# First attention: ranks and penalties of the threshold on GpSimd, ties counted in the second unit, maxima turned at the head of the last unit

### What is the reference?

```python
# L = 256, U = min(L, int(5 * log(L))) = 27, 16 heads of width 8
scores = jnp.einsum('bhqd,bhkd->bhqk', Q, K) / math.sqrt(D)
thresh = jax.lax.top_k(scores, U)[0][..., -1:]
scores = jnp.where(scores < thresh, -jnp.inf, scores)
attn = jax.nn.softmax(scores, axis=-1)
context = jnp.einsum('bhqk,bhkd->bhqd', attn, V)
...
x = x + attn0(layernorm(x)); x = x + experts(layernorm(x))     # 16 experts, top 1, capacity 160
x = x + attn1(layernorm(x)); x = x + mlp(layernorm(x))         # rotary attention; 128-512-128
```

### What does the change do?

GpSimd computes the ranks (rank_lists) and the penalties (find_short) instead of VectorE; the constant SEQ - 8 of the first rank goes into the constants of need, and find_short subtracts and then turns what is negative into the penalty. VectorE counts ties in unit 1 of the following group's step instead of unit 3, and adds the penalties and chooses the threshold around list_second of unit 3. turn_peaks goes ahead of the rebuilds of unit 3, and a chunk's four scatters are issued in four successive steps.

```diff
-        need = sb("need", [P, CANDS])
+        need = sb("need", [P, 2, CANDS])
...
+            def rank_lists(h, p):
+
+                it = 2 * h + p
+                pool.wait_ge(ties_done, it + 1)
+                pool.wait_ge(signs_done[1], JH * it + JH)
+                nc.gpsimd.tensor_tensor(rank[:], ties[:], side[:, p], ALU.subtract).then_inc(rank_step, 1)
+                pool.wait_ge(rank_step, 4 * it + 1)
+                nc.gpsimd.tensor_tensor(rank[:, :, 1], rank[:, :, 1], rank[:, :, 0], ALU.subtract).then_inc(rank_step, 1)
+
+            def find_short(h, p):
+
+                it = 2 * h + p
+                if since(h, p, 1):
+                    pool.wait_ge(cand_done, it)
+                nc.gpsimd.tensor_tensor(short[:, :, 0:8], rank[:, :, 0:1].to_broadcast([P, UT, 8]),
+                                        need[:, 0, 0:8].unsqueeze(1).to_broadcast([P, UT, 8]), ALU.subtract).then_inc(rank_step, 1)
+                pool.wait_ge(rank_step, 4 * it + 2)
+                nc.gpsimd.tensor_tensor(short[:, :, 8:CANDS], rank[:, :, 1:2].to_broadcast([P, UT, CANDS - 8]),
+                                        need[:, 1, 0:CANDS - 8].unsqueeze(1).to_broadcast([P, UT, CANDS - 8]), ALU.subtract).then_inc(rank_step, 1)
+                pool.wait_ge(rank_step, 4 * it + 4)
+                nc.gpsimd.tensor_scalar(short[:], short[:], 0.0, -OUT_OF_REACH, ALU.is_lt, ALU.mult).then_inc(short_done, 1)
...
-            def scatter(c):
-
-                if c == 0:
+            def scatter(c, n):
+
+                if c == 0 and n == 0:
                     pool.wait_ge(zeroed, 16)
                 pool.wait_ge(slots_ready, c + 1)
-                for t in range(c * CH, (c + 1) * CH):
-                    pool.indirect_dma_start(dispatched[:, :], bass.IndirectOffsetOnAxis(slot_idx[:, t:t + 1], 0),
-                                            xn_all[:, t, :], None).then_inc(scattered, 16)
+                t = c * CH + n
+                pool.indirect_dma_start(dispatched[:, :], bass.IndirectOffsetOnAxis(slot_idx[:, t:t + 1], 0),
+                                        xn_all[:, t, :], None).then_inc(scattered, 16)
...
                         split_peaks(0, *k)
+                    if live(k[0]):
+                        rank_lists(*k)
+                        find_short(*k)
                     if live(s[0]):
                         stage_v(0, 2 * s[0] + s[1])
 
-                for it in range(ITERS + 3):
+                for it in range(ITERS + 6):
                     if it - 1 in OUT_AT:
                         rstd(1, OUT_AT[it - 1])
                     step(it // 2, it % 2)
                     if it - 6 in OUT_AT:
                         route_slots(OUT_AT[it - 6])
-                        scatter(OUT_AT[it - 6])
+                    for n in range(CH):
+                        if it - 6 - n in OUT_AT:
+                            scatter(OUT_AT[it - 6 - n], n)
...
                             turned_scores(0, *s, j)
+                        if j == 3 and live(k[0]):
+                            turn_peaks(0, *k)
                         if live(first_list[0]):
                             rebuild(0, *first_list)
                         if j == 1 and live(t[0]):
@@ -1111,9 +1142,6 @@
                             if live(k[0]):
                                 pe.wait_ge(pkT_saved[0], 2 * k[0] + k[1])
                             sum_values(0, *v)
-                        if j == 3 and live(k[0]):
-                            turn_peaks(0, *k)
...
             def count_ties(h, p):
 
                 it = 2 * h + p
+                dve.wait_ge(second_done, JH * it + JH)
+                nc.vector.tensor_tensor(same[:], lists(p)[:, :, 0:2, :], lists(p)[:, :, 0:2, 7:8].to_broadcast([P, UT, 2, 8]), ALU.is_equal)\
+                    .then_inc(same_done, 1)
+
+            def sum_ties(h, p):
+
+                dve.wait_ge(same_done, 2 * h + p + 1)
+                nc.vector.tensor_reduce(ties[:], same[:], AX_X, ALU.add).then_inc(ties_done, 1)
+
+            def leave_short(h, p):
+
+                it = 2 * h + p
                 dve.wait_ge(last_done, JH * it + JH)
-                nc.vector.tensor_tensor(same[:], lists(p)[:, :, 0:2, :], lists(p)[:, :, 0:2, 7:8].to_broadcast([P, UT, 2, 8]), ALU.is_equal)\
-                    .then_inc(thr_step, 1)
-
-            def sum_ties(h, p):
-
-                dve.wait_ge(thr_step, 6 * (2 * h + p) + 1)
-                nc.vector.tensor_reduce(ties[:], same[:], AX_X, ALU.add).then_inc(thr_step, 1)
-
-            def rank_lists(h, p):
-
-                it = 2 * h + p
-                dve.wait_ge(thr_step, 6 * it + 2)
-                nc.vector.scalar_tensor_tensor(out=rank[:].rearrange("p u r -> p (u r)"), in0=ties[:].rearrange("p u r -> p (u r)"), scalar=float(SEQ - 8),
-                                               in1=side[:, p].rearrange("p u r -> p (u r)"), op0=ALU.add, op1=ALU.subtract).then_inc(thr_step, 1)
-
-            def rank_second(h, p):
-
-                dve.wait_ge(thr_step, 6 * (2 * h + p) + 3)
-                nc.vector.tensor_tensor(rank[:, :, 1], rank[:, :, 1], rank[:, :, 0], ALU.subtract).then_inc(thr_step, 1)
-
-            def find_short(h, p):
-
-                dve.wait_ge(thr_step, 6 * (2 * h + p) + 4)
-                nc.vector.tensor_tensor(short[:, :, 0:8], rank[:, :, 0:1].to_broadcast([P, UT, 8]),
-                                        need[:, 0:8].unsqueeze(1).to_broadcast([P, UT, 8]), ALU.is_lt)
-                nc.vector.tensor_tensor(short[:, :, 8:CANDS], rank[:, :, 1:2].to_broadcast([P, UT, CANDS - 8]),
-                                        need[:, 0:CANDS - 8].unsqueeze(1).to_broadcast([P, UT, CANDS - 8]), ALU.is_lt).then_inc(thr_step, 1)
-
-            def leave_short(h, p):
-
-                dve.wait_ge(thr_step, 6 * (2 * h + p) + 5)
-                nc.vector.scalar_tensor_tensor(out=cand[:], in0=short[:], scalar=-OUT_OF_REACH, in1=top[:, p, :, 7:KEEP],
-                                               op0=ALU.mult, op1=ALU.add).then_inc(thr_step, 1)
+                dve.wait_ge(short_done, it + 1)
+                nc.vector.tensor_tensor(cand[:], short[:], top[:, p, :, 7:KEEP], ALU.add).then_inc(cand_done, 1)
 
             def choose(h, p):
 
                 it = 2 * h + p
                 if since(h, p, 2):
                     dve.wait_ge(masked, JH * (it - 1))
-                dve.wait_ge(thr_step, 6 * it + 6)
+                dve.wait_ge(cand_done, it + 1)
                 nc.vector.tensor_reduce(thr[:, p], cand[:], AX_X, ALU.max).then_inc(thr_done, 1)
 
             def max_half(h, p, hp):
@@ -1406,37 +1415,29 @@
                     if placed is not None and j < 2:
                         route_place(placed, j)
                     if count:
-                        count_ties(*k)
+                        leave_short(*k)
                     if j == 2 and live(t[0]):
                         reciprocals(0, 2 * t[0] + t[1])
                     if live(second_list[0]):
                         list_second(*second_list)
+                    if count:
+                        choose(*k)
                     if picked is not None:
                         route_pick(picked, 2 * j + 1)
-                    if count:
-                        sum_ties(*k)
                     if j == 2 and live(t[0]):
                         contexts(0, 2 * t[0] + t[1])
                     if leave:
                         list_third(*last_lists)
-                    if count:
-                        rank_lists(*k)
+                    if j == 1 and live(k[0]):
+                        count_ties(*k)
                     if leave:
                         leave_third(*last_lists, 0)
-                    if count:
-                        rank_second(*k)
+                    if j == 1 and live(k[0]):
+                        sum_ties(*k)
                     if leave:
                         leave_third(*last_lists, 1)
-                    if count:
-                        find_short(*k)
-                    if leave:
                         list_last(*last_lists, 0)
-                    if count:
-                        leave_short(*k)
-                    if leave:
                         list_last(*last_lists, 1)
-                    if count:
-                        choose(*k)
...
             for i in range(CANDS):
-                nc.vector.memset(need[:, i:i + 1], float(TOPU - i))
+                nc.vector.memset(need[:, 1, i:i + 1], float(TOPU - i))
+                if i < 8:
+                    nc.vector.memset(need[:, 0, i:i + 1], float(TOPU - i - (SEQ - 8)))
```

More of the change, by code:

```diff
@@ L181, in build @@
         third_read, last_done = sem("third_read"), sem("last_done")
-        thr_step, thr_done = sem("thr_step"), sem("thr_done")
+        same_done, ties_done, rank_step, short_done = sem("same_done"), sem("ties_done"), sem("rank_step"), sem("short_done")
+        cand_done, thr_done = sem("cand_done"), sem("thr_done")
```

(3 more changed lines are left out.)

### What does the profiler show before the change?

The page is one execution under the profiler, slowest core; times in us unless marked ns, Lnnn a source line. Parts: engine busy times, 40 slices in busy tenths (PEclk is TensorE's granted clock), DMA queues, the critical chain, the costliest instruction groups (busy, mean ns, idle before and its releaser), DMA issues.

```text
span 919.1 us, 16528 instructions
## 1 busy us (share of the span) xinstructions
PE 660.5 (72%) x4761; PEld 390.3 (42%) x4808; DVE 726.9 (79%) x2431; ACT 583.0 (63%) x1693; POOL 431.8 (47%) x739
## 2 busy tenths in 40 slices
PE   6567777778687777777777877289174877778777
PEld 3233434344344344343434433189142444444445
DVE  6599999999999999999999994226376677777552
ACT  5577878888688787787877773022042677676521
POOL 3255647464474673645665457331657333332130
PEclk9799998999899998899998988589686899999989
DMA  2234010010010100100020011064112222221001
GB/s 80 74 105 120 25 37 21 16 42 15 18 40 14 44 26 26 32 14 27 15 59 24 24 47 52 17 168 120 45 29 70 81 87 85 79 85 53 2 12 34
DMA packets 44644, 45.11 MB, mean 49 GB/s; under 512 B 4580, under 2 KB 34276, under 8 KB 44556
## 3 DMA queue, kind: packets, MB, share of 16 engines
q1 hardware_dynamic: 42252, 37.77, 13.2%
q0 software_dynamic: 2304, 6.29, 2.4%
HBM read 33.04 MB, written 11.01 MB: 48 GB/s over the span
## 4 chain that ended last, share of the span: by engine, by line
DVE 41%; PE 22%; issue 11%; ACT 11%; POOL 8%; DMA 6%; SPq 1%; DVEq 0%; ACTq 0%; POOLq 0%
DVE rest L1315 8%; DVE top L1310 7%; DVE top L1296 6%; DVE top L1303 6%; ACT sign L701 6%; DVE top L1321 5%; PE ps L1072 3%; DMA ring<-parts_d 2%; PE ps L1194 2%; PE ps L1038 2%; PE ps L1203 2%; DMA parts_d<-hT 2%; PE ps L999 2%; PE ps L947 2%; POOL xn_all L601 2%
## 5 line engine op out<-in xcount | busy, mean ns | idle before, releaser
L467 POOL TENSOR_SCALAR drop<-s_sb,thr 128x256 bf16<-128x256 f32 x256 | 230.6, 920 | 164.7 <-DVE thr L1370 164.6
L701 ACT ACTIVATE sign<-s_sb,top 128x256 bf16<-128x256 f32 x512 | 253.2, 496 | 43.2 <-DVE top L1296 41.2
L999 PE MATMUL ps<-sign,far_b 128*128 128x512 bf16 x209 | 86.0, 412 | 87.4 <-DVE top L1321 68.5
L1000 PE MATMUL ps<-ones_b,low_b 128*128 128x512 bf16 x256 | 103.1, 403 | 17.2 <-ACT sign L701 15.1
L1296 DVE MAX8 top<-s_sb 128x8 f32<-128x256 f32 x256 | 95.0, 412 | 16.8 <-ACT s_sb L711 16.5
L1315 DVE MATCH_REPLACE8 rest<-top,ps 128x256 f32<-128x256 f32 x256 | 104.4, 413 | 0.0
L1004 PE MATMUL ps<-ring 128*128 128x256 bf16 x512 | 102.8, 284 | 0.0
L1038 PE MATMUL ps<-ring 128*128 128x256 bf16 x512 | 97.0, 287 | 6.0 <-ACT e_sb L679 3.5
L1321 DVE MAX8 top<-rest 128x8 f32<-128x256 f32 x256 | 98.0, 414 | 0.0
L1310 DVE MAX8 top<-ps 128x8 f32<-128x256 f32 x256 | 96.0, 416 | 2.2 <-PE ps L1004 2.2
L1303 DVE MAX8 top<-ps 128x8 f32<-128x256 f32 x256 | 94.9, 412 | 2.1 <-PE ps L1004 2.1
(11 more groups left out here) (163 smaller groups left out, 1254.3 us busy)
## 6 DMA issues: line engine op xcount, KB each, us to landing
parts_d<-hT SPq DMA_DIRECT2D x96, 64.0 KB, 2.6
ring<-parts_d SPq DMA_DIRECT2D x102, 48.0 KB
ring<-parts_d SPq DMA_DIRECT2D x34, 144.0 KB
ring<-parts_d SPq DMA_DIRECT2D x45, 96.0 KB
ring<-parts_d SPq DMA_DIRECT2D x15, 288.0 KB
ring<-in_w SPq DMA_DIRECT2D x16, 256.0 KB, 2.9
ring<-in_w POOLq DMA_DIRECT2D x16, 256.0 KB, 3.8
dispatched<-zero_rows SPq DMA_DIRECT2D x1, 1280.0 KB, 7.3
```

The lines of the kernel that those rows point to most:

```text
L467: ins = nc.gpsimd.tensor_scalar(drop[:, j, qt, :], s_sb[:, p, u, :], thr[:, p, u:u + 1], None, ALU.is_lt)
L701: ins = nc.scalar.activation(sign[:, r, j % 2, qt, :], s_sb[:, p, u, :], ACT.Sign, scale=-1.0, bias=top[:, p, u, 8 * r + 7:8 * r + 8], acc ...
L999: nc.tensor.matmul(out, far_b[:], sign[:, r, j % 2].rearrange("p q n -> p (q n)"), start=True, stop=False, skip_group_check=True)
L1000: nc.tensor.matmul(out.rearrange("p (a n) -> p a n", n=P), low_b[:], ones_b[:].unsqueeze(1).to_broadcast([P, JH, P]), start=False, stop=Fa ...
```

### What were the times without the change?

| | value |
|---|---|
| median of 3 runs | 918.23 us |
| the profiled execution, its time | 920.91 us |
| its span | 919.1 us |
| busy: TensorE / VectorE / ScalarE / GpSimd | 72% / 79% / 63% / 47% |
| chain that ended last | VectorE 41%, TensorE 22%, issue 11%, ScalarE 11%, GpSimd 8%, DMA 6% |

### What was expected?

The prediction took VectorE to bound the first attention: 918.2 us less 15.4 for four operations leaving VectorE and 3.8 for the earlier turn of the maxima gave 899 us, range 892 to 908.

### What happened to the run time?

The kernel now needs 3.7% less time.

The changed kernel takes 886.47 us (median of 4 runs, 884.5 to 887.74) against 919.81 us for the kernel before (median of 4, 916.54 to 922.12): a ratio of 0.963, 95% interval 0.96 to 0.966, or 33 us. The forecast was 899 us with a range of 892 to 908, so the gain came as forecast in its direction but is larger than the range allows.

A forecast was written before the change was run, and what follows sets the result against it.

The forecast's parts named there:

- VectorE bounds the stage: First attention, slices 3 to 23: VectorE, busy 90% or more, sets the time, so shortening its work per group counts.
- Four operations leave VectorE: First attention, 32 groups: two ranks and two comparisons leave VectorE, saving 0.48 us a group, 15.4 us in all.
- GpSimd would have the penalties ready in time: Last unit of each group: GpSimd's five added operations, about 2.3 us with handovers, fit its 5.51 us threshold wait.
- The earlier turn frees ScalarE: First attention: turning maxima earlier removes ScalarE's 1.96 us wait per group; scores reach VectorE sooner, credited 3 to 4 us.
- The other stages keep their time: Outside the first attention: no change in time, so no term in the sum.
- The way to no gain, late penalties: Penalties late behind GpSimd's work, 0.6 us in each of 32 groups: about 918 to 922 us; within 0.5% 0.08, slower 0.04.
- the earlier threshold: Last unit of each group: threshold ahead of the third list, some 2.5 us earlier, so masks start earlier; no separate credit.

### Why was the forecast too small?

The forecast was 899 us (892 to 908); measured were 886.5. The main cause of the gain, 29 of the 33 us, is two edits that need each other: turning the maxima early opened a loop over TensorE, ScalarE and VectorE that had set the length of a group, and only then did the four operations that VectorE gave away shorten it. With the early turn alone the kernel took 908.2 us and with everything but the early turn 912.6 us, 10 and 6 us less than the 918.7 us of the kernel before, timed beside them; with both it took 886.5 us, 33 us less than the 919.8 us timed beside it.

- **That VectorE bounds the stage, so that each group gains what leaves VectorE: right only in part.** It was busy for over 90%, but its length per group was set by a loop: the last lists release a rebuild on TensorE, the turn of the maxima stood behind that rebuild, ScalarE waited 1.96 us per group for the turned maxima with its exponentials and signs behind it, so it saved the scores of the next group's unit 0 late, and VectorE waited for those. The loop took 15.88 us in the kernel before and 15.92 us with the turn put back late in the changed kernel. Moving work off VectorE had left the loop as long, because the ranks and comparisons left it (0.48 us) while candidates and threshold, which had stood in the shadow of the wait, went into it (0.53 us).
- **Four operations leave VectorE, 0.48 us a group, 15.4 us in all: right once the loop is open.** With the operations put back on VectorE, nearly clear of a collision with GpSimd, the kernel took 903.2 us, so they are worth 16.7 us (17.6 by the mean group). With the turn left late the same removal shortened the mean group by 0.05 us, so it was luck that the change also opened the loop for it. Reading them start to start (0.07 us for an operation that counts 0.16 us busy) was the right way. The Trainium skill, "Vector Engine (DVE) Microarchitecture Reference", section "Measured stream behaviour on trn2", gives about 1.04 ns a column and 75 ns per instruction after overlap; the trace agrees: 0.21 us start to start for 136 columns where that makes an estimated 0.22 us, and 0.07 us for 16 columns where it makes 0.09.
- **GpSimd would have the penalties ready in time: right.** It took 2.1 us (2.3 forecast), and was done 3 us ahead in the median group, 1.4 us in the tightest.
- **The earlier turn frees ScalarE, worth another 3 to 4 us: this is the step that failed.** The mechanism was named, its size was put too low by a factor of three. The stretch before the wait (unit 0's, from one first list on VectorE to the next) fell from 3.81 to 3.43 us in the median, 0.38 x 32 = 12 us, and the early turn alone took 10 us off the kernel. The list of waits showed only 8.1 us in 26 waits between 60 and 510 us, since an idle time counts from the end of an operation that overlaps the next, and the forecast credited less than half of even that. The forecast also added the two terms, as though one could be had without the other.
- **"The other stages keep their time": nearly.** They gave 3.9 us in the profiled pair, of which 3.3 us come after the last addition of the second attention. Among the seven profiled kernels (before, changed and five variants) this stretch takes 37.3 to 37.5 us in three and 34.1 to 34.5 us in four; in the three TensorE's granted clock is at its lower level (1.2 GHz) for 9 to 10 us of it, in the four for 3 to 4 us. Before it fell TensorE had been about as busy in either kind, 19.2 of the 27 us in the kernel before and 19.1 in the changed one. What decides which kind an execution is stays open, so these 3 us are not shown to come from the change. With 12 us for the turn the forecast's sum would have been 891 us, just below its range; these 3 to 4 us are the rest.
- **The way to no gain, late penalties: did not occur.** And the earlier threshold, which the forecast also mentioned, brings the groups nothing: with it put late again a group took the same 14.87 us, though TensorE then waited 43.6 us for masks instead of 11.5.
- **What was not tried alone:** the scatters spread over four steps, which the forecast gave no term. The kernel before with the early turn alone and the changed kernel with the four operations back on VectorE (903.2 us) differ by the scatters, the earlier threshold, the tie counts' place and what is left of the collision; their mean groups take 16.05 and 15.98 us, so all of these together show as about 2 us in the stage.

Sum: 0.52 us of removed work and 0.38 us of removed waiting make 0.90 us a group, 29 us for 32; 4 us lie behind the stage.

### What carries over to other kernels?

An engine that is busy over 90% of a stage can still be paced by a loop: look for a small idle time that recurs once per iteration, follow its releaser round, and ask whether the work to be removed stands inside the loop or in the shadow of its wait. If a change removes work and opens the loop at once, the terms do not add: time each part alone and both together, for alone each may look worth far less (here 10 and 6 us of 33). Take idle times from start to start, not from the wait column, where operations overlap.

### Not expected of the hardware

A VectorE operation with two operands in SBUF (16 columns, 0.15 us) took 1.01 us when it began 0.18 us into a 1.16 us GpSimd operation of 128x512 that also has two operands in SBUF, and ended with it; nine times in one kernel, and moving it 0.8 us later took the kernel from 912.8 to 903.2 us. Beside the same kind of GpSimd operation VectorE's MATCH_REPLACE8, which reads its scores from PSUM, kept its 0.41 us, and so did MAX8, which has one operand in SBUF. The Trainium skill says so in "SBUF — State Buffer", section "SBUF: two separate sides": the pair of ports that VectorE and GpSimd share is "an exclusive lock, not a bandwidth split", taken on VectorE's side by an operation with two SBUF inputs; the traces here agree, with GpSimd's operation the first to start and VectorE's 0.86 us longer.
